# Three MLPs fused with their norms, two of them in bf16 parts, the expert bias on VectorE, and constant products ahead of waits of TensorE

## The edit

The norm, the ternary weights of the next MLP and the MLP become one stage, in which TensorE makes hidden tile n while it multiplies tile n - 8 (n - 12 in the third MLP), and the norm of the next group runs meanwhile. In the second and the third MLP each moving operand is split into three bf16 tiles (high, middle, low) whose sum is the f32 value, and the ternary weights are bf16, so each product becomes three bf16 ones. In the third the hidden norm's scale is applied after the second product, and its bias goes through the weights once. The experts' bias is loaded on all partitions and added by VectorE. A stage may take `idle=n`: TensorE then begins it with 2n products of the constant `avg` with itself (128x128, f32) into bank 7, whose result is not read. That is set to 6 in each norm stage, 4 in the ternary stage, 5 in the fused MLPs, the second attention layer and one attention front, 24 in the depthwise convolutions and the stage after one, 100 while the experts' rows are scattered, 20 in the routing, 72 in the causal convolution and 8 in the token choice. The clearing of the last stage's semaphores on GpSimd comes after its other work in the stage.

```diff
-    def __init__(self, k, *names):
-        self.k, self.names = k, names
+    def __init__(self, k, *names, idle=0):
+        self.k, self.names, self.idle = k, names, idle
 
     def __enter__(self):
         k, nc = self.k, self.k.nc
@@ -47,19 +48,26 @@
         self.own = list(self.sems.values())
         self.blk = ExitStack()
         self.block = self.blk.enter_context(nc.Block())
-        before = k.before
+        idle = self.idle
+        if idle:
+            @self.block.tensor
+            def _(pe):
+                for _ in range(2 * idle):
+                    nc.tensor.matmul(k.ps[7][:, 0:P], k.const("avg"), k.const("avg"), start=True, stop=True)
+        return self
+    def __getitem__(self, name):
+        return self.sems[name]
+    def __exit__(self, *e):
+        before = self.k.before
...
+def normed_mlp(k, src, w1, w2, b1, act, finish, gain=None, bias=None, split=False, coming=None, raw=None, turned=None, eps=None):
...
+    nc, ps, hid, x, HC = k.nc, k.ps, k.hid, k.x, 8
+    at = lambda ap, g: ap[:, :, g * G:(g + 1) * G]
+    NSTEP = NG * HC
+    per = CC * (1 if bias is None else 2)
+    up, down = ps[2:4], lambda g, m: ps[4 + 2 * (g % 2) + m]
+    xs, hs = split_buffers(k) if split else (None, None)
...
+            @s.block.tensor
+            def _(pe):
+                def raise_(n):
+                    g, m = n // HC, n % HC
+                    if n >= 2:
+                        pe.wait_ge(s["hidden_ready"], n - 1)
+                    if m == 0:
+                        pe.wait_ge(s["x_low"] if split else s["normed"], g + 1 if split else per * (g + 1))
                     for c in range(CC):
-                        mm = nc.tensor.matmul(up[m % 4][:], w1[:, c, m * P:(m + 1) * P], groups(src[:, c], g),
-                                              start=c == 0, stop=c == CC - 1)
+                        for i in range(3 if split else 1):
+                            moving = xs[:, g % 2, i, c] if split else at(x, g)[:, c]
+                            mm = nc.tensor.matmul(up[n % 2], w1[:, c, m * P:(m + 1) * P], moving, start=c == 0 and i == 0,
+                                                  stop=c == CC - 1 and (i == 2 or not split))
                     mm.then_inc(s["up_ready"], 1)
-                pe.wait_ge(s["down_free"], g * CC + CC)
-                for h in range(hc):
-                    pe.wait_ge(s["hidden_ready"], g * hc + h + 1)
+                def lower(n):
+                    g, h = n // HC, n % HC
+                    if h == 0 and g >= 2:
+                        pe.wait_ge(s["finished"], CC * (g - 1))
+                    pe.wait_ge(s["low"] if split else s["hidden_ready"], n + 1)
                     for m in range(CC):
-                        mm = nc.tensor.matmul(down[m][:], w2[:, h, m * P:(m + 1) * P], hid[:, h], start=h == 0, stop=h == hc - 1)
-                mm.then_inc(s["down_ready"], 1)
-        @s.block.scalar
-        def _(a):
-            a.sem_inc(s["up_free"], 4)
-            with a.Fori(0, NG) as g:
-                for m in range(hc):
-                    a.wait_ge(s["up_ready"], g * hc + m + 1)
-                    nc.scalar.activation(hid[:, m], up[m % 4][:], act, bias=b1[:, m:m + 1]).then_inc(s["hidden_ready"], 1)
-                    a.wait_ge(s["hidden_ready"], g * hc + m + 1)
-                    a.sem_inc(s["up_free"], 1)
-        @s.block.vector
-        def _(dve):
-            steps = Steps(dve, s["step"])
-            dve.sem_inc(s["down_free"], CC)
-            with dve.Fori(0, NG) as g:
-                steps.restart()
-                dve.wait_ge(s["down_ready"], g + 1)
-                for m in range(CC):
-                    finish(down[m][:], m, g, steps).then_inc(s["down_free"], 1)
+                        for i in range(3 if split else 1):
+                            moving = hs[i][:, h] if split else hid[:, h]
+                            mm = nc.tensor.matmul(down(g, m), w2[:, h, m * P:(m + 1) * P], moving, start=h == 0 and i == 0,
+                                                  stop=h == HC - 1 and (i == 2 or not split))
+                    mm.then_inc(s["consumed"], 1)
+                norm.mean(pe, 0, at(x, 0)), norm.var(pe, 0)
+                for n in range(NSTEP + HC):
+                    g, m = n // HC, n % HC
+                    if g + 1 < NG and m == 1:
+                        norm.mean(pe, g + 1, at(x, g + 1))
+                    if g + 1 < NG and m == 3:
+                        norm.var(pe, g + 1)
+                    if n < NSTEP:
+                        raise_(n)
+                    if n >= HC:
+                        lower(n - HC)
+                    if tern and n == NSTEP - HC + 2:
+                        pe.wait_ge(s["centred"], CC * NG)
+                        tern.spread(pe, norm.mean_bank)
...
+                def hidden(n):
+                    m = n % HC
+                    a.wait_ge(s["up_ready"], n + 1)
+                    if n >= HC:
+                        if split:
+                            a.wait_ge(s["rest_ready"], n - HC + 1)
+                        else:
+                            a.wait_ge(s["consumed"], n - HC + 1)
+                    nc.scalar.activation(hid[:, m], up[n % 2], act, bias=b1[:, m:m + 1]).then_inc(s["hidden_ready"], 1)
+                def high(n):
+                    a.wait_ge(s["hidden_ready"], n + 1)
+                    if n >= HC:
+                        a.wait_ge(s["consumed"], n - HC + 1)
+                    nc.scalar.activation(hs[0][:, n % HC], hid[:, n % HC], ACT.Copy).then_inc(s["high"], 1)
+                def middle(n):
+                    a.wait_ge(s["rest_ready"], n + 1)
+                    nc.scalar.activation(hs[1][:, n % HC], rest[:, n % 3], ACT.Copy).then_inc(s["middle"], 1)
+                def x_high(g):
+                    a.wait_ge(s["normed"], per * (g + 1))
+                    if g >= 2:
+                        a.wait_ge(s["up_ready"], HC * (g - 1))
+                    nc.scalar.activation(xs[:, g % 2, 0], at(x, g), ACT.Copy).then_inc(s["x_high"], 1)
+                def x_middle(g):
+                    a.wait_ge(s["x_rest"], g + 1)
+                    nc.scalar.activation(xs[:, g % 2, 1], at(x, g), ACT.Copy).then_inc(s["x_middle"], 1)
...
+                def rests(n):
+                    dve.wait_ge(s["high"], n + 1)
+                    if n >= 3:
+                        dve.wait_ge(s["low"], n - 2)
+                    nc.vector.tensor_tensor(rest[:, n % 3], hid[:, n % HC], hs[0][:, n % HC], ALU.subtract).then_inc(s["rest_ready"], 1)
+                def low(n):
+                    dve.wait_ge(s["middle"], n + 1)
+                    nc.vector.tensor_tensor(hs[2][:, n % HC], rest[:, n % 3], hs[1][:, n % HC], ALU.subtract).then_inc(s["low"], 1)
+                def x_rest(g):
+                    dve.wait_ge(s["x_high"], g + 1)
+                    nc.vector.tensor_tensor(at(x, g), at(x, g), xs[:, g % 2, 0], ALU.subtract).then_inc(s["x_rest"], 1)
+                def x_low(g):
+                    dve.wait_ge(s["x_middle"], g + 1)
+                    nc.vector.tensor_tensor(xs[:, g % 2, 2], at(x, g), xs[:, g % 2, 1], ALU.subtract).then_inc(s["x_low"], 1)
+                def ready(g):
+                    dve.wait_ge(s["consumed"], HC * (g + 1))
+                    for m in range(CC):
+                        finish(down(g, m), m, g, st).then_inc(s["finished"], 1)
...
+                    if tern:
+                        if n == HC - 1:
+                            dve.wait_ge(s["raw_in"], 16)
+                            tern.sums(dve)
+                        if n == NSTEP - 4:
+                            tern.thresholds(dve, norm.mean_bank)
+                        if n in (NSTEP - 2, NSTEP):
+                            tern.below(dve, (n - NSTEP + 2) // 2)
+                        if n in (NSTEP + 2, NSTEP + 4):
+                            tern.finish(dve, (n - NSTEP - 2) // 2)
+                ready(NG - 1)
+            @s.block.gpsimd
+            def _(pool):
+                for g in range(NG):
+                    norm.pair(pool, g, at(src, g), at(x, g))
...
+        normed_mlp(k, a, W["fc1"], W["fc2"], k.vec("L0_attn_fc1_b"), ACT.Gelu, finish, gain=k.vec("L0_attn_norm2_g"), bias=k.vec("L0_attn_norm2_b"),
+                   coming=k.io["L0_ffn"], raw=wide(k.b), turned=first_ternary(k), eps=1e-5)
...
-    layernorm(k, h, k.x)
-    ternary(k, [(k.flat(w, "L0_ffn", "W1"), k.flat(w, "L0_ffn", "W1")), (k.flat(w, "L0_ffn", "W2"), k.flat(w, "L0_ffn", "W2"))], 1e-5)
-    mlp(k, k.x, W["W1"], W["W2"], k.vec("L0_ffn_b1"), ACT.Relu, lambda p, m, g, st:
-        nc.vector.scalar_tensor_tensor(groups(h[:, m], g), p, k.vec("L0_ffn_b2", m), groups(h[:, m], g), ALU.add, ALU.add))
+    W = ternary_weights(k, first_ternary(k), "L0_ffn")
+    normed_mlp(k, h, W["W1"], W["W2"], k.vec("L0_ffn_b1"), ACT.Relu, lambda p, m, g, st:
```

(178 more changed lines are left out.)

329 lines of the change are left out of this document (229 added, 100 removed).

## The program it belongs to

```python
# L0_attn ends with an MLP (gelu, 256 -> 1024 -> 256) on a norm with gain and bias
# L0_ffn: weights become -1, 0 or 1
h = relu(einsum('bsd,fd->bsf', x, quantize(W1)) + b1)
out = einsum('bsf,df->bsd', h, quantize(W2)) + b2
# L1_ffn: ternary weights, and a norm of the 1024 hidden channels
h = einsum('btd,hd->bth', x, absmean(W_fc))
h = gelu(h)
h = layernorm(h, ln_w, ln_b)
out = einsum('bth,dh->btd', h, absmean(W_proj))
# L2_ffn: 8 experts on gathered rows, 512 rows each
hmid = gelu(einsum('ecd,edf->ecf', exp_in, W1) + b1)
exp_out = einsum('ecf,efd->ecd', hmid, W2) + b2
```

## Baseline

| What | us |
|---|---|
| time, median of 3 runs (lowest, highest) | 2658.87 (2656.12, 2660.46) |
| profiled execution | 2654.36 |
| its span | 2652.6 |
| TensorE busy | 2022.0 (76%) |
| VectorE busy | 1360.5 (51%) |
| ScalarE busy | 1161.5 (44%) |
| GpSimd busy | 598.5 (23%) |
| mean granted clock of TensorE | 0.873 |
| first MLP, norm / MLP | 262 to 281.5 / 281.6 to 397 |
| second MLP, norm / ternary / MLP | 397 to 414.6 / to 430 / to 544.4 |
| third MLP, norm / ternary / MLP | 643 to 661 / to 675.6 / to about 847 |
| bias products of the experts, first and last start | 1482.5 and 1717.5 |

### Profiler output for the unedited kernel

The page is one execution under the profiler, slowest core; times in us unless marked ns, Lnnn a source line. Parts: engine busy times, 40 slices in busy tenths (PEclk is TensorE's granted clock), DMA queues, the critical chain, the costliest instruction groups (busy, mean ns, idle before and its releaser), DMA issues. The chain is left out here.

```text
span 2652.6 us, 26557 instructions
## 1 busy us (share of the span) xinstructions
PE 2022.0 (76%) x7846; PEld 1094.4 (41%) x7870; DVE 1360.5 (51%) x2176; ACT 1161.5 (44%) x2783; POOL 598.5 (23%) x464
## 2 busy tenths in 40 slices
PE   5683997997898978787780999936276899896577
PEld 3252443433333434343450566523133555554155
DVE  4356213034435379457842111057958888887434
ACT  3562322244342368326730111124757777775323
POOL 1010000011000232222205011100007888780000
PEclk8897997999898999899985999966558999997787
DMA  2000000000002100000003122120003110100200
GB/s 93 0 0 0 0 1 31 0 16 32 0 0 85 75 1 1 0 0 1 1 1 128 72 100 96 48 93 1 0 3 75 52 53 30 46 1 1 82 1 32
DMA packets 22356, 83.12 MB, mean 31 GB/s; under 512 B 3807, under 2 KB 6376, under 8 KB 17784
## 3 DMA queue, kind: packets, MB, share of 16 engines
q1 hardware_dynamic: 18312, 69.36, 7.5%
q0 software_dynamic: 3072, 8.46, 0.9%
q10 hardware_dynamic: 866, 3.95, 0.4%
HBM read 62.54 MB, written 19.22 MB: 31 GB/s over the span
## 5 line engine op out<-in xcount | busy, mean ns | idle before, releaser
L2296 PE MATMUL banks<-dbl,consts 128*128 128x512 f32 x512 | 243.6, 599 | 2.1 <-ACT a L2347 1.2
L1525 ACT ACTIVATE hid<-banks,neg 128x128 f32<-128x128 f32 x512 | 179.8, 379 | 84.8 <-DVE neg L1549 65.8
L2396 DVE TENSOR_TENSOR_SCAN hid<-banks,hid 128x1024 f32<-128x1024 f32 x86 | 196.6, 2286 | 22.2 <-ACT banks L2330 14.8
L2340 ACT ACTIVATE dbl<-banks,dbn 128x256 f32<-128x256 f32 x384 | 154.6, 477 | 85.7 <-PE banks L2287 85.6
L1830 ACT ACTIVATE hid<-banks,vecs 128x512 f32<-128x512 f32 x64 | 44.0, 687 | 199.7 <-PE banks L1799 199.7
L2287 PE MATMUL banks<-consts,hid 128*128 128x128 f32 x688 | 100.1, 281 | 41.0 <-DVE hid L2396 23.6
L377 PE MATMUL banks<-x,weights 128*128 x256 | 115.0, 609 | 10.4 <-ACTq L389 5.6
L2287 PEld LDWEIGHTS banks<-consts,hid 128*128 128x128 f32 x688 | 81.0, 144 | 95.0 <-DVE hid L2396 52.1
L1810 PE MATMUL banks<-w,hid 128*128 128x256 f32 x512 | 119.1, 386 | 0.0
L394 ACT ACTIVATE hid<-banks,vecs 128x512 f32<-128x512 f32 x64 | 44.0, 687 | 164.9 <-PE banks L377 164.9
L2296 PEld LDWEIGHTS banks<-dbl,consts 128*128 128x128 f32 x512 | 88.5, 193 | 66.5 <-issue 62.7
(11 more groups left out here) (457 smaller groups left out, 4368.2 us busy)
## 6 DMA issues: line engine op xcount, KB each, us to landing
w<-in_moe SPq DMA_DIRECT2D x16, 1024.0 KB
x<-b_rows SPq DMA_DIRECT2D x32, 256.0 KB, 3.1
c<-rows_in SPq DMA_DIRECT2D x8, 520.0 KB, 8.3
weights<-in_L_ffn SPq DMA_DIRECT2D x1, 4104.0 KB, 12.6
weights<-in_L_ffn SPq DMA_DIRECT2D x2, 2048.0 KB, 8.1
rows_in<-c SPq DMA_DIRECT2D x2, 2048.0 KB, 9.7
rows_back<-c SPq DMA_DIRECT2D x2, 2048.0 KB, 18.3
scale<-b_rows SPq DMA_DIRECT2D x16, 256.0 KB, 3.1
```

Source lines behind the costliest of these rows:

```text
L1525: ins = nc.scalar.activation(e[:, c, h * N:(h + 1) * N], src[:, h], ACT.Exp, bias=neg[:, c, h:h + 1], accum_out=tot[:, c, h:h + 1])
L2296: mm = nc.tensor.matmul(yT[a], k.const("ident"), zT[i % 2][:, 2 * a:2 * a + 2].rearrange("p b m -> p (b m)"), start=n == 0, stop=n == ST - 1)
L2340: ins = nc.scalar.activation(zT[i % 2][:, b], hT[u][:, t * C:(t + 1) * C], ACT.Copy, scale=dbn[:, g * BG + b, ST + n:ST + n + 1])
L2396: v.tensor_tensor_scan(fold(h), fold(dA[i % 2]), fold(h), 0.0, ALU.mult, ALU.add).then_inc(s["scanned"], 1)
```

## Expected

TensorE was taken to set the time where the change acts. Second MLP minus 30, third minus 52, first minus 3, experts minus 21 and the constant's products minus 5 make minus 111 us: 2548 us, range 2518 to 2585.

## Measured

The edit saved 2.3% of the run time.

The changed kernel takes 2597.59 us against 2659.66 before it, measured together: a ratio of 0.9767, with a 95% interval of 0.9750 to 0.9784. That is 62 us less; 111 were forecast, and the time lies outside the range. The profiled execution's span is 2595.0 us, 57.6 less than before.

| Stretch | before | after | change | forecast |
|---|---|---|---|---|
| start to the last product ahead of the convolution before the first MLP | 248.8 | 247.8 | -1.0 | |
| from there to the first MLP's last addition | 147.8 | 150.5 | +2.7 | -3 |
| second MLP, with norm and ternary weights | 147.8 | 120.2 | -27.6 | -30 |
| second attention layer, to its last product | 97.1 | 96.3 | -0.8 | |
| from there to the third MLP's last addition | 205.7 | 193.7 | -12.0 | -52 |

What follows compares the result with a forecast made beforehand.

Steps and rivals of the forecast that it cites:

- Bf16 parts cost what was reckoned: MLP products of 128x512: about 220 ns per bf16 part, so three cost 660 ns against 868 for the f32 product.
- Second MLP: Second MLP with norm and ternary stages: 148 us falls to 118 with bf16 parts and overlap, minus 30.
- Third MLP: Third MLP with norm and ternary stages: 204 us falls to 152, averages from 48 products to 32, minus 52.
- The prediction's own way to be slower: ScalarE, VectorE and GpSimd's chain sets 5 us per hidden tile, not about 3; with norm delays 2675 us; slower: chance 0.02.
- First MLP: First MLP: products stay f32 and it gains only overlap, minus 3 us.
- The experts: Experts, TensorE full: 22.2 us of bias products leave the path, VectorE's additions hide but for about 1 us, minus 21.
- The constant's products: Ahead of later stages: warming TensorE gains about 1.5 us each, delaying first averages where waits were short; minus 5 net.

## Afterwards

### Why the prediction missed

The prediction was faster by 111 us, 2548; measured was faster by 62, 2597.59 against 2659.66 (ratio 0.9767, 0.9750 to 0.9784). The direction and two of the terms held; the range, 2518 to 2585, did not hold the time.

**The main cause of what was gained.** TensorE has less to do in the two places where it was full, the second MLP and the experts. The second MLP with its norm and ternary weights went from 147.8 to 120.2 us, and the experts from 258.6 to 233.7; together 52.5 of the 57.6 us between the two profiled spans. In the second MLP the bf16 parts did it: TensorE's busy time fell by 26.2 us there, from 126.78 to 100.54, and its idle time only from 21.0 to 19.7. Running norm, ternary weights and MLP together gained little by itself. That is read from the two traces; no run put the f32 products back. In the experts it was the bias product, gone from TensorE: with it put back the experts took 258.6 us again.

**The main cause of what was missing.** The third MLP, with 40 of the missing microseconds. GpSimd was given 95 us of work there, which lengthens VectorE's instructions and itself stands in the chain that makes the parts: with that work cut to 8 columns per instruction, the third MLP fell from 193.7 to 163.5 us.

**Bf16 parts cost what was reckoned (held).** The estimate was 220 ns for a bf16 matmul of 512 columns and 868 for the f32 product. In the changed kernel, at a granted clock of 1.00, six of them run in 1.30 us, 217 ns each:

```profile
674.27 1.46 PE L1230 MATMUL banks<-d,tern 128*128 128x512 bf16 x6
675.57 0.59 PE L1243 MATMUL banks<-b,tern 128*128 128x512 bf16 x2
```

The Trainium skill, "TensorE: Matmul & The Clock Gate", section "Back-to-back issue gap", gives an isolated gap of columns / 2.4 + 2.5 ns, which for 512 columns is 216. The trace agrees with that form, at 217 ns and with a weight load per matmul. For a sustained stream of weight load and matmul pairs the same section gives about 131 ns at 512 columns. This trace, which is such a stream, doesn't show that, and the 217 ns measured decide.

**Second MLP (held, 27.6 for 30).** TensorE was busy 100.69 of 120.50 us. GpSimd does 4.94 us of work in that stage, and VectorE's instructions keep their short lengths (0.689 and 0.684 us for the two subtractions per tile).

**Third MLP (the step that failed: 12 us gained where 52 were forecast).** The sum took TensorE as the limit there, like in the second, with 16 us for all its waits and the tail, and gave the work of VectorE and GpSimd on each tile no term. Measured, from the first product of the parts on, TensorE is idle for 42.5 us. The stage gives GpSimd three jobs, 95 us in all, and the two engines slow each other. Centring, high part and rest (VectorE's three instructions per tile) took 101.2 us instead of the 61.3 that they take with GpSimd's work cut; behind them ScalarE and GpSimd waited, and TensorE waited 25.5 us in all for third parts. With GpSimd's pair additions cut to 8 columns the stage fell from 193.7 to 174.0 us; with its subtraction cut as well to 163.5, and centring, high part and rest returned to 0.687, 0.479 and 0.751 us. With all of GpSimd's work in place and only the average read from PSUM instead of SBUF, centring never took over 0.693 us (1.765 before), the three instructions fell to 87.0 us and the stage to 184.7, the kernel to 2584.05.

So up to 30 of the 40 missing microseconds are GpSimd's share. That VectorE's slowing costs time is shown by the last of these runs: 14.2 us less of VectorE, 9.0 less of the stage. How the other 21 divide is open. The cuts took away VectorE's slowing, the queueing in front of the third parts (9.9 us in sum over the 32 tiles, 2.5 with both cuts), and GpSimd's own time in the chain together: the subtraction of every third part, and the pair additions that each average waits for.

The Trainium skill, "SBUF — State Buffer", section "SBUF: two separate sides", says that one pair of ports is an exclusive lock between GpSimd and a VectorE instruction that is in a two-port mode or, against a GpSimd instruction that reads SBUF, has two SBUF inputs, and that the one which comes second waits for the whole instruction. The trace agrees as to which instructions are hit: the two with two SBUF operands and the f32 to bf16 copy with a factor (0.473 to 1.497 us) are, the centring with one PSUM operand is not.

The other 10 us are terms of the sum that were too small. With GpSimd's work cut, at 163.5 us against the forecast 152, the first product of the parts comes 17.4 us after the stage's start, where 14 were taken; TensorE is then busy for 124.9 us, where 122 were, and idle for 21.2, where 16 were.

**The prediction's own way to be slower** named the longer chain of ScalarE, VectorE and GpSimd per tile as the pace-setter in both MLPs with parts, at 5 us per tile instead of 3. It came true for the third MLP alone, and there nearly in its size: the middle took 103 us for 23 steps, 4.5 us each, averages included. In the second, TensorE was busy 100.69 of 120.50 us.

**First MLP (missed: 2.7 us slower, 3 faster forecast).** Overlap hid the ternary weights and three of four norms on VectorE and ScalarE, but there was little idle time of TensorE to fill. From the norm's first product to the MLP's end it was busy 124.05 of 132.96 us before, and 124.75 of 134.78 after. The norm's average products were TensorE's work before as well (12.51 of the norm's 19.50 us); the prediction's remark that TensorE has little to do in the norm and ternary stages of the second MLP fits the ternary stage (1.17 of 15.40 us) and not the norm (13.31 of 17.60). The new stage starts with TensorE not yet full. Two stretches of the changed kernel:

```profile
263.50:292.00 28.50, 21.37 (x43) 8.57 (x42) 10.31 (x14) 13.31 (x18) 2.63 (x3) 0.89 0.15 62
292.00:395.00 103.00, 103.00 (x242) 45.59 (x240) 23.67 (x31) 27.14 (x38) 0.00 (x0) 1.00 0.00 0
```

From 292 us TensorE is full at the whole clock; before that it is busy 21.37 of 28.50 us at a granted clock of 0.89, that is, partly at the lower of its two levels (1.2 and 2.4 GHz). No run took this stage apart.

**The experts (held, 24.9 for 21).** TensorE was busy 252.79 of 254 us before and 213.48 of 214 after. With the bias made by a product again, the kernel took 2626.06 us, 28 more, and the experts 258.6. The forecast took the 22.2 us in which bias records are in flight, less 1. From start to start, a block of a pair of bias records and 16 others is 0.79 us longer than 16 records alone, 25.3 us over 32 blocks: the bias records take 20 of them, and the records next to them the others.

**The constant's products (missed: nothing for 5).** Without any of them the kernel took 2593.62 us, ratio 0.9756 (0.9737 to 0.9776), which can't be told from the 0.9767 with them. The forecast counted a warm start at 1.5 us each and little for delays. In the profiled executions about 8 us gained by the end of the combining are lost in two norms and three ternary stages (52.1 us without, 59.9 with), where the product that the stage waits for stands behind 8 to 12 constant ones.

### What to carry to other kernels

When work is handed to GpSimd to relieve VectorE, price both at their lengths while the other runs: here 95 us of GpSimd's work made three VectorE instructions 40 us longer. The centring with an operand in PSUM was free of it, so beside a busy GpSimd an operand that comes from TensorE is better read in its bank than copied to SBUF first. Splitting f32 into three bf16 parts pays where TensorE is full and one operand is exact in bf16, and only as long as the instructions that make the parts stay shorter than the products. Warming products belong where the next product is at least as far away as they last.

### What was not expected of the hardware

GpSimd's instructions grow as well: its 512-column subtraction averaged 1.430 us with the pair additions beside it and 1.363 without, between 1.149 and 2.138, and the addition of squares averaged 1.597, with 1.258 for the shortest. A GpSimd instruction of 8 columns took 0.19 us at the shortest and, by group, 0.28 to 0.51 on average.

Two product records with a single row of weights, 256 columns, take 320 and 304 ns from start to start, where those with 128 rows follow one another every 216. The record right behind such a pair takes 320 ns as well, and the one ahead of the next pair 309; the others keep 216.
